# Last layer of a four-layer network: the output bias added by accumulating transfers, and three pieces of TensorE's order moved

### What does this kernel compute?

```python
def silu_ffn(x, W_gate, W_up, W_down):                     # layer 0
    return (silu(x @ W_gate.T) * (x @ W_up.T)) @ W_down.T
def dyn_cond(x, e, ...):                                   # before layers 0, 2, 3
    h = gelu(gelu(e @ W0 + b0) @ W1 + b1)
    att = softmax(h @ W2 + b2)                             # 8 kernels per sequence
    w = einsum('bk,koi->boi', att, weight[..., 0])
    return einsum('boi,bih->boh', w, x) + (att @ bias_k)[:, :, None]
def L3_ffn(x, weight, bias, gate_w, in_channel_scale, out_channel_scale):
    xf = x.reshape(-1, 512)
    routing = softmax(xf @ gate_w.T, axis=1)               # 8 experts
    in_scale = routing @ in_channel_scale
    out_scale = routing @ out_channel_scale
    return xf * in_scale @ sign(weight).T * out_scale + bias
# x is (64, 32, 512) f32
x = x + silu_ffn(dyn_cond(x))            # layer 0
x = x + lora_top2(conv1d(x))             # layer 1
x = x + expert_bias_top8(dyn_cond(x))    # layer 2
x = x + L3_ffn(dyn_cond(x))              # layer 3, the one that is changed
```

### What was edited?

GpSimd's four additions of the bias per group (`bias_3`) become one DMA per group, issued on GpSimd's queue, which reads the bias row block from DRAM, broadcast over the four tiles, and accumulates into `x_all`. The bias is no longer held in SBUF, so its load goes away, and a product into an unused bank that had read it reads another tile. On TensorE the output scale of the first tile of group 0 goes ahead of the input scales; the router of group 1 goes ahead of the first product of group 0, not behind it; the transposes of the routing of the following group go ahead of the last chunk of tile 2; the output scale of tile 3 goes behind the first chunk of the mixing, and for the last group behind the product of its first tile. On VectorE the rescale of the last tile of group 2 goes behind the input scaling of group 3, not into its middle.

```diff
@@ -158,7 +158,6 @@
         rbT, tsum = small2[:, 0:1], small2[:, GT:2 * GT]
         eb2 = sb("eb2", [P, D])
         wsg = sb("wsg", [P, S, D])
-        bias3 = sb("bias3", [P, D])
         inc3 = sb("inc3", [P, D])
         outc3 = sb("outc3", [P, D])
         rcat = sb("rcat", [P, GT, P])
@@ -315,7 +314,7 @@
         s_scaled_hi = sem("s_scaled_hi")
         s_scaled_lo_even = sem("s_scaled_lo_even")
         s_scaled_lo_odd = sem("s_scaled_lo_odd")
-        s_bias3 = sem("s_bias3")
+        s_bias3 = [sem(f"s_bias3_{g}") for g in range(G)]
         s_rescaled = sem("s_rescaled")
         s_tail = sem("s_tail")
         s_out = sem("s_out")
@@ -330,7 +329,7 @@
 
         MIXED2 = 4 * (G - 1) + 4 * G
 
-        LOADS23 = 16 * 9
+        LOADS23 = 16 * 8
 
         def order2(g):
 
@@ -454,7 +453,7 @@
             bias(1, 2)
             sp.wait_ge(s_up, G * M)
             for dst, src in ((eb2, "eb2"), (inc3, "inc3"), (outc3, "outc3"), (wsg, "wsg"),
-                             (wr2, "wr2"), (wr3, "wr3"), (bias3, "bias3")):
+                             (wr2, "wr2"), (wr3, "wr3")):
                 sp.dma_start(dst[:], A[src]).then_inc(s_weights23, 16)
             for h in range(2):
                 sp.dma_start(rbT[h * E2:(h + 1) * E2], A["rb2"][0:1, :].rearrange("o e -> e o")).then_inc(s_weights23, 16)
@@ -627,11 +626,11 @@
 
             def bias_3(g):
                 pool.wait_ge(s_cond_mm[3], S * (g + 1))
-                for j in range(g * GT, (g + 1) * GT):
-                    pool.tensor_tensor(x_all[:, j, :], x_all[:, j, :], bias3[:], ALU.add).then_inc(s_bias3, 1)
+                pool.dma_start(x_all[:, g * GT:(g + 1) * GT, :], A["bias3"].unsqueeze(1).broadcast_to([P, GT, D]),
+                               accum_op=ALU.add).then_inc(s_bias3[g], 16)
 
             def finish_3(g, js):
-                pool.wait_ge(s_bias3, GT * (g + 1))
+                pool.wait_ge(s_bias3[g], 16)
                 for j in js:
                     pool.wait_ge(s_rescaled, g * GT + j + 1)
                     xg = x_all[:, g * GT + j, :]
@@ -904,7 +903,7 @@
                 if g:
                     turn_c(g + 1, (0, 1))
                     pe.wait_ge(s_x_new[2], GT * g)
-                    mm(bank(7), ones[:], bias3[:])
+                    mm(bank(7), ones[:], eb2[:])
                     turn_c(g + 1, (2, 3))
                     turn_weights(g)
                     experts2(g, 0)
@@ -980,8 +979,9 @@
                         pe.wait_ge(s_rescaled, GT * (g - 1) + j + 1)
                     mm(bank(j), wT[:, cols(j)], out_w[:]).then_inc(s_out_scale, 1)
 
-            def cond3(g):
-                cond(3, g, UPPER, [(lambda s=s: pe.wait_ge(s_scaled, S * (g - 1) + s + 1)) for s in range(S)])
+            def cond3(g, second):
+                free = [(lambda s=s: pe.wait_ge(s_scaled, S * (g - 1) + s + 1)) for s in range(S)]
+                cond(3, g, UPPER, [free[0], lambda: (second(), free[1]()), free[2], free[3]])
 
             lora_a_router(0)
             pe.wait_ge(s_x_new[0], G * GT)
@@ -1003,23 +1003,32 @@
             turn_routing(0)
             pe.wait_ge(s_w_hi, 3)
             pe.wait_ge(s_w_lo, 2)
+            pe.wait_ge(s_wT3, 1)
+            out_scales(0, (0,))
             in_scales(0)
-            out_scales(0)
+            out_scales(0, (1, 2, 3))
+            pe.wait_ge(s_scaled, 1)
+            router3(1)
             for g in range(G - 1):
                 sign_product(g, 0)
-                router3(g + 1)
+                if g:
+                    router3(g + 1)
                 sign_product(g, 1, (0, 1))
                 turn_logits3(g + 1)
                 sign_product(g, 1, (2, 3))
-                sign_product(g, 2)
+                sign_product(g, 2, (0, 1, 2))
                 turn_routing(g + 1)
+                sign_product(g, 2, (3,))
                 sign_product(g, 3, (0, 1))
                 in_scales(g + 1)
                 sign_product(g, 3, (2, 3))
-                out_scales(g + 1)
+                out_scales(g + 1, (0, 1, 2))
                 if g + 2 < G:
-                    cond3(g + 2)
-            for j in range(GT - 1):
+                    cond3(g + 2, lambda: out_scales(g + 1, (3,)))
+                else:
+                    sign_product(g + 1, 0)
+                    out_scales(g + 1, (3,))
+            for j in range(1, GT - 1):
                 sign_product(G - 1, j)
             pe.wait_ge(s_osc, NT)
             for h, n in enumerate(HALVES):
@@ -1439,9 +1448,11 @@
                 if g:
                     scale_out(g - 1, range(1, GT - 1))
                 scale_in(g, (0, 1))
-                if g:
+                if 0 < g < G - 1:
                     scale_out(g - 1, range(GT - 1, GT))
                 scale_in(g, (2, 3))
+                if g == G - 1:
+                    scale_out(g - 1, range(GT - 1, GT))
                 split_x(g, 1)
                 split_x(g, 3)
                 if 0 < g < G - 1:
@@ -1452,7 +1463,7 @@
                 if h == 0:
                     dve.wait_ge(s_x_new[3], NT - GT)
                 tt(t1[:, GT - 1, n], osc[:, GT - 1, n], bank(GT - 1 + h)[:, n], ALU.mult).then_inc(s_rescaled, 1)
-            dve.wait_ge(s_bias3, NT)
+            dve.wait_ge(s_bias3[G - 1], 16)
             dve.wait_ge(s_rescaled, NT + 1)
             n = HALVES[1]
             tt(x_all[:, NT - 1, n], x_all[:, NT - 1, n], t1[:, GT - 1, n], ALU.add).then_inc(s_tail, 1)
```

### What did one profiled run look like?

One profiled execution on the slowest core, in us unless ns is written; L12 is line 12 of the kernel. 1 busy time (PEld: TensorE's weight loads), 2 busy tenths in 40 slices (PEclk: granted clock), 3 DMA queues, 4 the chain that ended last, 5 costly groups with the idle time before them and its releaser, 6 DMA issues.

```text
span 552.6 us, 6980 instructions
## 1 busy us (share of the span) xinstructions
PE 533.2 (96%) x2647; PEld 394.3 (71%) x2647; DVE 251.8 (46%) x537; ACT 140.8 (25%) x247; POOL 171.7 (31%) x165
## 2 busy tenths in 40 slices
PE   7999999999999999999999999999999999949996
PEld 6788888888888888888888886453536545627784
DVE  3532333722123522225423326271725278896775
ACT  4322222322223222223222221000001256432332
POOL 3699991400000300001103900130002000194986
PEclk9999999999999999999999999999999999988999
DMA  8498330295000320000305004989989449551213
GB/s 306 148 421 309 93 99 0 70 144 108 0 0 0 94 76 0 0 0 1 95 1 135 1 0 63 166 121 250 126 197 229 95 145 181 96 95 59 77 58 115
DMA packets 80534, 57.67 MB, mean 104 GB/s; under 512 B 61696, under 2 KB 66816, under 8 KB 79744
## 3 DMA queue, kind: packets, MB, share of 16 engines
q1 hardware_dynamic: 77840, 42.09, 34.4%
q0 software_dynamic: 2592, 15.21, 9.3%
q10 hardware_dynamic: 80, 0.08, 0.0%
HBM read 35.04 MB, written 12.81 MB: 87 GB/s over the span
## 4 chain that ended last, share of the span: by engine, by line
PE 93%; DVE 5%; ACT 1%; DMA 1%; issue 0%; POOL 0%; DVEq 0%; POOLq 0%
PE ps L660 91%; DVE c_lo L1162 2%; PE ps L850 1%; DVE cT L1162 1%; DVE xs L1162 1%; DMA pack_a<-in_pack_a 1%; DVE t L1162 0%; DVE cT L1336 0%; PE ps L811 0%; DVE c_lo_odd L1162 0%; PE ps L864 0%; PE ps L967 0%; ACT c_hi_odd L1036 0%; ACT wT L1036 0%; POOL silu L557 0%
## 5 line engine op out<-in xcount | busy, mean ns | idle before, releaser
L660 PE MATMUL ps<-c_lo,wl 128*128 128x512 f32 x448 | 172.9, 390 | 0.3 <-POOL c_lo L515 0.3
L660 PE MATMUL ps<-c_hi,wl 128*128 128x512 f32 x448 | 173.0, 390 | 0.1
L1162 DVE TENSOR_TENSOR hff<-silu,ps 128x512 f32<-128x512 f32 x56 | 38.5, 688 | 162.1 <-PE ps L660 162.1
L660 PEld LDWEIGHTS ps<-c_lo,wl 128*128 128x128 f32 x448 | 84.1, 188 | 18.6 <-POOL c_lo L515 0.7
L660 PEld LDWEIGHTS ps<-c_hi,wl 128*128 128x128 f32 x448 | 84.0, 188 | 18.0 <-ACT c_hi L1036 0.8
L660 PE MATMUL ps<-wl,h_hi 128*128 128x512 f32 x224 | 87.7, 391 | 0.0
L660 PE MATMUL ps<-wl,h_lo 128*128 128x512 f32 x224 | 87.2, 389 | 0.0
L1162 DVE TENSOR_TENSOR h_lo<-hff,h_hi 128x512 fp32r<-128x512 f32 x56 | 47.2, 843 | 39.1 <-ACT h_hi L1036 39.1
L1036 ACT ACTIVATE h_hi<-hff 128x512 fp32r<-128x512 f32 x56 | 35.4, 632 | 112.5 <-DVE hff L1162 112.5
L1070 ACT ACTIVATE silu<-ps 128x512 f32<-128x512 f32 x56 | 33.5, 598 | 116.3 <-PE ps L660 116.3
L515 POOL TENSOR_TENSOR c_lo<-cT,c_hi 128x512 fp32r<-128x512 f32 x8 | 10.7, 1343 | 156.9 <-ACT c_hi L1036 156.9
(11 more groups left out here) (181 smaller groups left out, 601.9 us busy)
## 6 DMA issues: line engine op xcount, KB each, us to landing
wl<-in_wl POOLq DMA_DIRECT2D x14, 768.0 KB, 9.3
stg<-y_dram SPq DMA_DIRECT2D x64, 128.0 KB, 5.1
xs<-in_x SPq DMA_DIRECT2D x4, 1024.0 KB, 8.0
x_all<-in_x SPq DMA_DIRECT2D x1, 4096.0 KB, 14.8
y_dram<-prod SPq DMA_DIRECT2D x16, 256.0 KB, 2.2
x_dram<-x_all SPq DMA_DIRECT2D x4, 1024.0 KB, 6.9
x_all<-cS POOLq DMA_DIRECT2D x4, 1024.0 KB, 7.1
out_x<-x_all SPq DMA_DIRECT2D x15, 256.0 KB, 2.0
```

The lines of the kernel that those rows point to most:

```text
L660: return pe.matmul(o, l, r, start=start, stop=stop)
L1162: return dve.tensor_tensor(o, a, b, op)
```

### What were the times without the change?

| | |
|---|---|
| time, median of 3 runs | 555.39 us (554.42 to 556.16) |
| profiled execution: time, span | 554.72 us, 552.6 us |
| mean granted clock of TensorE | 0.994 of full speed |
| busy over the span: TensorE, VectorE, ScalarE, GpSimd | 96%, 46%, 25%, 31% |
| last layer, 490 to 500 us: TensorE busy, granted clock | 2.86 of 10.00 us, 0.72 |
| 496 to 500 us: TensorE busy, granted clock | 1.78 of 4.00 us, 0.50 |
| 529 to 538 us: TensorE busy, granted clock | 9.00 of 9.00 us, 1.00 |
| GpSimd's instructions without a pause | 487.99 to 497.61 us |

### What was expected?

The prediction took TensorE to bound the kernel, with one standstill in the last layer. Savings of 8.2 us (first group), 0.3 (both middle groups) and 0.6 (last) summed to 9.1 us, giving 546.3 us, range 544.6 to 549.0.

### Faster or slower?

The kernel now needs 1.7% less time.

The changed kernel takes 545.54 us (median of 4 runs, 545.05 to 545.86), the one before, in the same comparison, 555.21 us (554.42 to 556.16). The ratio is 0.9825, 95% interval 0.9813 to 0.9837: 9.7 us or 1.75% faster. The profiled execution's span went from 552.6 to 544.0 us.

The account below looks back on a forecast made before the run.

Parts of the forecast that it names:

- The cause: Last layer, group 0: VectorE's 8.93 us low-half subtract is held off while GpSimd works back to back on SBUF.
- First group, 8.2 us: Group 0 of the last layer: second tile's product starts at 492.6 to 494.0 instead of 501.47 us, about 8.2 us saved.
- TensorE's clock: Last layer, 496 to 500 us: TensorE's pause also lowers its clock, to 0.50.
- Middle groups, 0.3 us: Two middle groups: TensorE's saving ahead of the output scale is taken back, the next router awaiting VectorE; 0.3 us for both.
- Last group, 0.6 us: Last group: the 0.69 us rescale leaves the chain to the low half, last output scale moves behind first product; 0.6 us net.
- The way to the other side: Transfers' issue or landing holds VectorE or residual adds longer, about 3 us in each group; near 559 us; slower 0.02.

### Why was the prediction right?

The prediction was 546.3 us with a range of 544.6 to 549.0; measured were 545.54 us. Its main cause holds, while two of its terms were off in opposite directions: the first group gave 0.9 us more than reckoned and the later groups 0.7 us less. That the sum came this close is in part luck, as the two misses cancel.

**The cause: right.** The prediction read the long VectorE subtract as held off by GpSimd, which worked back to back on SBUF. The measured gain comes from GpSimd's four bias additions of group 1, which no longer stand in one unbroken run with its two low halves (the low half is what a subtract of the high half leaves of the scaled input). In the kernel before, a VectorE subtract with both operands in SBUF took 8.93 us instead of about 0.68, and ended at 498.17 us, 0.56 us after GpSimd's run (487.99 to 497.61 us) had ended; TensorE waited 7.13 us for it. The timeline before has that subtract, GpSimd's two low halves, during the first of which it was started, and the last instruction of the run, which makes the block-diagonal matrix of the mixing (the block matrix below):

```profile
488.99 2.78 POOL L626 TENSOR_TENSOR c_lo<-cT,c_hi 128x512 fp32r<-128x512 f32 x2
489.24 8.92 DVE L1162 TENSOR_TENSOR c_lo<-cT,c_hi 128x512 fp32r<-128x512 f32 x1
...
496.34 1.27 POOL L527 TENSOR_TENSOR prod<-agg,pack_c 128x512 f32<-128x512 f32 x1
```

With nothing but the transfers in place of the adds the kernel took 546.76 against 555.61 us, 8.8 of the 9.7 us. With all adds kept and only those of group 1 begun after VectorE's low halves it took 548.80 us, so the adds' work as such is not what cost. With short pauses between these adds the subtract ended 0.57 us after the first pause began, and the kernel took 552.11 us. With all adds in place and only the orders changed the subtract kept 8.75 us on the chain, and the kernel took 554.32 us.

The Trainium skill, "SBUF — State Buffer", section "Who interferes with whom", says that a VectorE instruction with two SBUF inputs contends with a GpSimd instruction that reads SBUF. The Trainium skill, "SBUF — State Buffer", section "SBUF: two separate sides", says that the one that starts first gets the shared ports for its whole instruction and the other blocks fully. The traces agree that the subtract is blocked: it ended 0.55 to 0.57 us after the end of a GpSimd instruction in all six kernels that were profiled. They show more than one instruction's hold, though: it lasted over a further six of GpSimd's in the kernel before, where the second low half, four adds and a block matrix came in turn after the one during which the subtract was started.

**First group, 8.2 us: right in kind, a little small.** Counted from GpSimd's issue of the last transfer of layer 2 to the second tile's product of group 0, 9.12 us were saved. That issue is at 482.48 us before and at 483.17 us after, so the profiled run after was 0.69 us late at this point. The prediction put the ends of the two VectorE halves at 491.6 and 492.3 us or, if the block matrix held the second off, 493.7. They were over at 492.65 us, or at 491.96 on the old count. The block matrix came too late to hold anything off (it began at 492.88 us), because the issue of the transfer stood ahead of it. Of the 9.12 us the transfers alone gave 7.70, and the other 1.42 came with the orders. TensorE's router product took 1.75 us behind the pause, at half clock, and still 1.08 us behind the short wait with the transfers alone, at full clock; now it runs in the wait. The rest is mostly that VectorE's low halves are over 0.32 us sooner than with the transfers alone, counted from the issue.

**TensorE's clock: right.** The granted clock was 0.50 from 496 to 500 us before, the lower of its two levels of 1.2 and 2.4 GHz, after TensorE had stood still since 491 us, and 1.00 after the change, where TensorE's longest wait there is 0.31 us. What the half clock takes showed when only the orders were changed: the pause stayed, products behind it ran at 0.63 us per matrix instruction instead of 0.40, and from the second tile's product of group 0 to that of group 2 it was 31.94 us instead of 29.96, more than the 1.76 us that the moved router had saved. The kernel took 554.32 us, 1.3 us less by the medians.

**Middle groups, 0.3 us: nothing came.** From the second tile's product of group 0 to that of group 2 it is 29.96 us before and 29.98 us after. The prediction's reason, that the saving is taken back because the next router waits for VectorE, holds and takes back all of it: TensorE reaches the router sooner and waits there 0.32 and 0.33 us for VectorE's last addition of the mixing, since VectorE's chain starts from the fourth product, which the change leaves where it is.

**Last group, 0.6 us: mis-sized, 0.12 us came** (11.92 us from group 2's second tile to group 3's before, 11.80 after). This is the step that missed: the prediction let the rescale's 0.69 us leave the chain to the last low half. It did not leave it. It went from the middle of the input scaling to just ahead of VectorE's two low halves, and the chain of waits after still has 0.60 us of it:

```profile
531.30 0.60 DVE t L1171
531.90 0.47 DVE c_lo_odd L1171
...
532.42 1.79 DVE c_lo_odd L1171
```

Counted from the first input scale of group 3 (536.70 us before, 528.39 after), VectorE's first low half began at 3.88 us before and 3.43 after, 0.45 us sooner, and its last one ended at 6.27 and 5.81 us, 0.46 us sooner. The last one began 0.63 us sooner, but it was recorded at 1.77 us instead of 1.60. I read this as two holds in a row: VectorE's first low half holds GpSimd's, recorded at 1.79 us (1.60 before), and GpSimd's holds VectorE's last. The kernel with the orders alone shows the same 1.79 us, and 0.14 us saved in this group. Whether the rescale behind both low halves would have done better was not tried. The timeline after:

```profile
531.82 2.38 DVE L1171 TENSOR_TENSOR c_lo_odd<-xs,c_hi_odd 128x512 fp32r<-128x512 f32 x2
531.86 1.79 POOL L625 TENSOR_TENSOR c_lo_odd<-xs,c_hi_odd 128x512 fp32r<-128x512 f32 x1 [0.31 <-ACT c_hi_odd L1045]
...
534.59 0.40 PE L659 MATMUL ps<-out_w,wT 128*128 128x512 f32 x1
```

GpSimd's ends at 533.65 us, VectorE's at 534.20, 0.55 us later, as in the first group. The output scale of the fourth tile, now behind this product, takes back 0.23 us, where the prediction had left about 0.1, and another 0.10 us went ahead of the input scales (5.27 us from the second tile's product of group 2 to the first of them before, 5.37 after).

**The way to the other side did not come about.** The prediction's strongest way to a slower kernel was that issue or landing of the transfers holds VectorE or the residual adds up for longer than the adds did. The transfers cost GpSimd 1.29 us each to issue, not 0.87, and landed in 9.3 to 13.0 us, not 6.9 to 9.2; yet VectorE's last subtract ended at 492.65 us beside an issue that had begun at 492.05, and one GpSimd add waited 2.33 us for a landing, off the chain. The expected 0.87 us was taken from transfers of the same size whose source lay in SBUF; the new ones read DRAM, broadcast. Whether the source or the traffic beside them makes them dearer was not separated.

**What is not sharp.** The orders are worth 1.3 us alone by the medians. On top of the transfers the ratios leave them about 1 us (0.9825 against 0.9841), but the two intervals overlap, so this is not clear of the noise. The median fell by 9.7 us and the profiled spans by 8.6: the changed kernel's profiled run was 0.69 us late on entering the last layer, in code that the change hardly touches, and the kernel with the transfers alone was there at 482.50 us, as the one before was at 482.48.

### What carries over to other kernels?

When a VectorE instruction that reads two SBUF operands takes many times its usual time, look at the GpSimd row beside it: if it ends about half a microsecond after a run of GpSimd instructions, the cure is the order of GpSimd's queue. Put off the work that nobody waits for (here the bias) until the halves that TensorE waits for are made, or turn it into a transfer; the removal of GpSimd's work matters less than the place of it, as one added wait on GpSimd brought 6.1 us here, against 8.8 us for the removal. And count a TensorE pause together with the half clock behind it: what is moved ahead of the pause leaves something else to run at half clock.

### What did the runs show of the hardware that was not expected?

- GpSimd kept VectorE out over six boundaries between its own instructions (8.92 us) and over one in the kernel whose adds were put off (3.12 us), but with the transfers alone VectorE's first subtract got in between GpSimd's two low halves, though no idle time stands between their records:

```profile
488.77 1.29 POOL L625 TENSOR_TENSOR c_lo<-cT,c_hi 128x512 fp32r<-128x512 f32 x1 [3.05 <-ACT c_hi L1035]
490.01 1.73 POOL L625 TENSOR_TENSOR c_lo<-cT,c_hi 128x512 fp32r<-128x512 f32 x1
489.25 1.36 DVE L1161 TENSOR_TENSOR c_lo<-cT,c_hi 128x512 fp32r<-128x512 f32 x1
```

  There GpSimd had stood idle for 3.05 us before its first low half; in the kernels where VectorE stayed out, a block matrix ran right ahead of it and the low half is recorded at 1.55 to 1.60 us instead of 1.29. The records of the two low halves overlap by 0.31 us in the kernel before and by 0.05 us here; the changed kernel, where VectorE got in too, has 0.04 us. When exactly a boundary lets VectorE in stays open.
- An accumulating transfer from DRAM, broadcast over four tiles, cost GpSimd 1.29 us (1.61 at most) against 0.87 us for one of the same 1,024 KB from SBUF, and took 10.4 us to land against 7.1 (medians). The stretches of the kernel differ as well as the source.
